# Two transformer layers on one core: norms shared by two engines, the experts' loads and logits moved into their norm, the second local tile projected before the first one's turn

### What does this kernel compute?

```python
h = _layernorm(x) * (1 + ca) + sa                     # norm 1
x = x + ga * L0_attn(h)                               # 4 x 1024 tokens, 16 heads of 8, causal, relative bias, + bo
h = _layernorm(x) * (1 + cb) + sb                     # norm 2
x = x + gb * L0_ffn(h)                                # 8 experts, the best 2 of them, LoRA of rank 16
h = _layernorm(x) * (1 + ca) + sa                     # norm 3 (layer 1's own columns)
x = x + ga * L1_attn(h)                               # 16 heads of 64, causal by a penalty of -50
h = _layernorm(x) * (1 + cb) + sb                     # norm 4
x = x + gb * L1_ffn(h)                                # 2 x (token shift, local attention, gated MLP)

# L0_ffn
scores = softmax(xf @ Wg.T); w, idx = top_k(scores, 2); w = w / w.sum()
h1 = xf W1 + (xf A1) B1 + b1;  h3 = xf W3 + (xf A3) B3 + b3
g = silu(h1) * h3;  y_e = g W2 + (g A2) B2 + b2;  y = sum_e gates_e * y_e
```

### What was edited?

- The four norms: each of the eight halves has its own PSUM bank (seven in turn). VectorE normalises two tiles of a half and ScalarE the other two; the evictions alternate between them. In norm 4 ScalarE normalises all tiles and VectorE does all evictions. The loops are unrolled.
- The addition of the gated output bias to x moves from norm 1 (VectorE) to the start of attention 0 (GpSimd).
- The scaling of w_q by -0.125 on GpSimd goes; ScalarE applies it where it evicts the projections of attention 1.
- The experts' loads are issued in norm 2, and TensorE computes the logits there, a half at a time, with h as the stationary operand, so that no turn of the logits follows. The LoRA factors lie at partitions 0, 32 and 64.
- In the experts' front six of the twelve merges' products go ahead of the turn of the gates, over six banks instead of four; VectorE makes the low parts of h for two chunks only, and GpSimd the others in the chunk loop.
- In local attention the projection of tile 1 goes ahead of the turn of tile 0, with the order of ScalarE and VectorE to match.

```diff
+        offset = ctx.enter_context(nc.sbuf_tensor(tag + "offset", [P, TILES], F32))
+        xn = ctx.enter_context(nc.sbuf_tensor(tag + "xn", [P, TILES, DIM], F32))
+        stats_done, var_done, std_done, rstd_done, turned = map(sem, ("stats", "var", "std", "rstd", "turned"))
+        xn_by_dve, xn_by_act, taken_by_dve, taken_by_act = map(sem, ("xn_by_dve", "xn_by_act", "taken_by_dve", "taken_by_act"))
         s_cols, c_cols = g.mod_cols[:, layer, 3 * which, :], g.mod_cols[:, layer, 3 * which + 1, :]
+        bank = lambda i: g.ps[:, i % 7, :]
+
+        def vector_tiles(i):
+            return () if shift else (4 * i, 4 * i + 1)
+
+        def scalar_tiles(i):
+            return tuple(t for t in range(4 * i, 4 * i + 4) if t not in vector_tiles(i))
+
+        def vector_takes(i):
+            return shift or i % 2 == 1
+
+        def wait_taken(pe, i):
+
+            if vector_takes(i):
+                pe.wait_ge(taken_by_dve, len([n for n in range(i + 1) if vector_takes(n)]))
+            else:
+                pe.wait_ge(taken_by_act, len([n for n in range(i + 1) if not vector_takes(n)]))
...
+                dve.scalar_tensor_tensor(offset[:], mv[:, :, 0], -1.0, rstd[:], ALU.mult, ALU.mult).then_inc(rstd_done, 1)
+
+                def take(i):
+                    b, t0 = i // 2, i % 2 * BANK
+                    dve.wait_ge(turned, i + 1)
+                    if shift:
+                        for rows, lag in ((TOP, 0), (LOW, 1)):
+                            last = dve.tensor_scalar(g.zA[rows, b, t0 + lag:t0 + lag + BANK], bank(i)[rows, :], c_cols[rows, b:b + 1],
+                                                     s_cols[rows, b:b + 1], ALU.mult, ALU.add)
+                    else:
+                        last = dve.tensor_scalar(g.hT[:, i * BANK:(i + 1) * BANK], bank(i), c_cols[:, b:b + 1], s_cols[:, b:b + 1],
+                                                 ALU.mult, ALU.add)
+                    last.then_inc(taken_by_dve, 1)
+
+                for i in range(HALVES + 2):
+                    if i < HALVES and vector_tiles(i):
+                        for t in vector_tiles(i):
+                            last = dve.tensor_scalar(xn[:, t, :], g.x[:, t, :], mv[:, t, 0:1], rstd[:, t:t + 1], ALU.subtract, ALU.mult)
+                        last.then_inc(xn_by_dve, 1)
+                    if i >= 2 and vector_takes(i - 2):
+                        take(i - 2)
 
             @block.scalar
             def _(act):
                 act.wait_ge(var_done, 2)
                 act.activation(std[:], std[:], ACT.Sqrt).then_inc(std_done, 1)
+                act.wait_ge(rstd_done, 2)
+
+                def take(i):
+                    b = i // 2
+                    act.wait_ge(turned, i + 1)
+                    act.activation(g.hT[:, i * BANK:(i + 1) * BANK], bank(i), ACT.Identity, bias=s_cols[:, b:b + 1],
+                                   scale=c_cols[:, b:b + 1]).then_inc(taken_by_act, 1)
+
+                for i in range(HALVES + 2):
+                    if i < HALVES:
+                        for t in scalar_tiles(i):
+                            last = act.activation(xn[:, t, :], g.x[:, t, :], ACT.Identity, bias=offset[:, t:t + 1], scale=rstd[:, t:t + 1])
+                        last.then_inc(xn_by_act, 1)
+                    if i >= 2 and not vector_takes(i - 2):
+                        take(i - 2)
                 if shift:
                     ahead.round_up(act)
-                with act.Fori(0, BATCH) as b:
-                    for half in range(2):
-                        act.wait_ge(turned, 2 * b + half + 3)
-                        for rows in (TOP, LOW) if shift else (slice(0, P),):
-                            dst = shifted(g.zA, rows, b, half * BANK, BANK) if shift else \
-                                g.hT[:, ds(b * SEQ + half * BANK, BANK)]
-                            last = act.activation(dst, g.ps[rows, half, :], ACT.Identity, bias=s_cols[rows, ds(b, 1)],
-                                                  scale=c_cols[rows, ds(b, 1)])
-                        last.then_inc(evacuated, 1)
 
             @block.tensor
             def _(pe):
-                pe.sem_inc(turned, 2)
-                pe.sem_inc(evacuated, 2)
-                with pe.Fori(0, BATCH) as b:
-                    for half in range(2):
-                        pe.wait_ge(xn_done, 2 * b + half + 1)
-                        pe.wait_ge(evacuated, 2 * b + half + 1)
-                        for t in range(4):
-                            last = pe.transpose(g.ps[:, half, t * P:(t + 1) * P], xn[:, 4 * half + t, :], g.ident[:])
-                        last.then_inc(turned, 1)
+                for i in range(HALVES):
+                    if vector_tiles(i):
+                        pe.wait_ge(xn_by_dve, i + 1)
+                    pe.wait_ge(xn_by_act, i + 1)
+                    if i >= 7:
+                        wait_taken(pe, i - 7)
+                    for t in range(4):
+                        last = pe.transpose(bank(i)[:, t * P:(t + 1) * P], xn[:, 4 * i + t, :], g.ident[:])
+                    last.then_inc(turned, 1)
+                    if which == 1 and layer == 0 and i >= 2:
+                        wait_taken(pe, i - 2)
+                        ahead.logits_of(pe, i - 2)
+                if which == 1 and layer == 0:
+                    for i in (HALVES - 2, HALVES - 1):
+                        wait_taken(pe, i)
+                        ahead.logits_of(pe, i)
...
+                for b in range(BATCH):
+                    rows = g.x[:, b * TB:(b + 1) * TB, :]
+                    pool.tensor_tensor(rows, rows, g.ga_bo[:, b:b + 1, :].to_broadcast([P, TB, DIM]), ALU.add).then_inc(bo_added, 1)
...
-        pool.wait_ge(self.w_in, 64)
-        pool.tensor_scalar(self.w_q[:], self.w_q[:], -0.125, None, ALU.mult).then_inc(self.ready, 1)
...
+                    scale = -0.125 if n < 2 else 1.0
+                    act.activation(part_of(J, n, 0), split_bank(n), ACT.Copy, scale=scale)
                     if m >= 2:
                         act.wait_ge(lo_done, m - 1)
-                    act.activation(whole[m % 2][:], split_bank(n), ACT.Copy).then_inc(whole_done, 1)
+                    act.activation(whole[m % 2][:], split_bank(n), ACT.Copy, scale=scale).then_inc(whole_done, 1)
...
+    def load(self, sp):
+        g = self.g
+        sp.dma_start(self.w_gate[:], g.w_gate).then_inc(self.gate_in, 16)
+        sp.dma_start(self.iota[:], g.iota).then_inc(self.loaded, 16)
+        for n in range(2):
+            rows = slice(32 * n, 32 * n + RANK)
+            sp.dma_start(self.left[rows, 0:EXPERTS * DIM], g.lora_a[:, n].rearrange("r e d -> r (e d)")).then_inc(self.loaded, 16)
+            sp.dma_start(self.right[rows, :], g.lora_b[:, n].rearrange("r e h -> r (e h)")).then_inc(self.loaded, 16)
+        rows = slice(64, 64 + RANK)
+        sp.dma_start(self.left[rows, :], g.lora_a2.rearrange("r e h -> r (e h)")).then_inc(self.loaded, 16)
+        sp.dma_start(self.right[rows, 0:EXPERTS * DIM], g.lora_b2.rearrange("r e d -> r (e d)")).then_inc(self.loaded, 16)
+        for dst, src in ((self.w1, g.w1), (self.w3, g.w3), (self.w2, g.w2), (self.b13, g.b13), (self.b2, g.b2)):
+            sp.dma_start(dst[:], src).then_inc(self.loaded, 16)
+
+    def prepare(self, pool):
+        pool.wait_ge(self.loaded, 16 * 12)
+
+    def logits_of(self, pe, i):
+
+        pe.wait_ge(self.gate_in, 16)
+        for t in range(4 * i, 4 * i + 4):
+            mm = pe.matmul(self.g.ps[:, 7, t * EXPERTS:(t + 1) * EXPERTS], self.g.hT[:, t * P:(t + 1) * P], self.w_gate[:],
+                           start=True, stop=True)
+        mm.then_inc(self.logit_mm, 1)
...
-                for c in range(CHUNKS):
-                    if c >= 2:
-                        pe.wait_ge(logit_out, c - 1)
-                    pe.matmul(g.ps[0:EXPERTS, 6 + c % 2, :], w_gate[:], g.hT[:, c * BANK:(c + 1) * BANK], start=True,
-                              stop=True).then_inc(logit_mm, 1)
-                pe.wait_ge(logit_out, CHUNKS)
-                for t in range(TILES):
-                    mm = pe.transpose(g.ps[:, 6, t * EXPERTS:(t + 1) * EXPERTS], logits_T[:, t * P:(t + 1) * P],
-                                      g.ident[0:EXPERTS, 0:EXPERTS])
-                mm.then_inc(turn_done, 1)
...
+                for n in range(6):
+                    merge(n, *merges[n])
                 pe.wait_ge(route, 7)
                 for c in range(CHUNKS):
                     if c >= 2:
                         pe.wait_ge(gate_out, c - 1)
                     for t in range(4):
-                        mm = pe.transpose(g.ps[0:EXPERTS, 4 + c % 2, t * P:(t + 1) * P], gates[:, 4 * c + t, :], g.ident[:])
+                        mm = pe.transpose(g.ps[0:EXPERTS, 6 + c % 2, t * P:(t + 1) * P], gates[:, 4 * c + t, :], g.ident[:])
                     mm.then_inc(gate_turned, 1)
+                for n in range(6, len(merges)):
+                    merge(n, *merges[n])
```

(88 more changed lines are left out.)

50 lines of the change are left out of this document (16 added, 34 removed).

### What does the profiler show before the change?

The page is one execution under the profiler, slowest core; times in us unless marked ns, Lnnn a source line. Parts: engine busy times, 40 slices in busy tenths (PEclk is TensorE's granted clock), DMA queues, the critical chain, the costliest instruction groups (busy, mean ns, idle before and its releaser), DMA issues. The chain is left out here.

```text
span 3691.1 us, 89989 instructions
## 1 busy us (share of the span) xinstructions
PE 3281.7 (89%) x35144; PEld 2206.6 (60%) x35144; DVE 2748.0 (74%) x5830; ACT 2094.8 (57%) x4211; POOL 1259.3 (34%) x871
## 2 busy tenths in 40 slices
PE   5799999969997999999999999999489998698888
PEld 3455555537886565666566655655377774477763
DVE  4567777725556888888888888888578887587767
ACT  2255565543332666666666666666366665466654
POOL 0000000001000334433343334433388883587760
PEclk7689999878998999999999999999699999899999
DMA  3201000010000222222222222222100000000000
GB/s 104 97 18 27 18 24 21 10 41 1 0 0 23 51 56 56 52 51 53 57 53 51 52 56 55 51 50 56 36 1 2 0 0 30 1 2 2 2 7 23
DMA packets 315528, 119.07 MB, mean 32 GB/s; under 512 B 290595, under 2 KB 304555, under 8 KB 314476
## 3 DMA queue, kind: packets, MB, share of 16 engines
q1 hardware_dynamic: 315164, 113.97, 12.1%
HBM read 36.23 MB, written 10.53 MB: 13 GB/s over the span
## 5 line engine op out<-in xcount | busy, mean ns | idle before, releaser
L1019 DVE CUSTOM_DVE_ANT_0 ps<-ps,a_later 128x1024 f32<-128x1024 f32 x512 | 625.5, 1222 | 196.0 <-PE ps L931 195.5
L1049 ACT ACTIVATE a_probs<-ps,a_row_min 128x1024 f32<-128x1024 f32 x512 | 573.0, 1119 | 332.4 <-DVE a_row_min L1019 332.3
L1025 DVE STREAM_TRANSPOSE a_probs<-a_probs 128x1024 f32<-128x1024 f32 x512 | 635.5, 1241 | 1.7 <-ACT a_probs L1049 1.6
L931 PE MATMUL ps<-a_k_part,a_q_part 64*128 64x512 f32 x3072 | 488.7, 426 | 44.7 <-ACT a_probs L1049 44.0
L968 PE MATMUL ps<-a_probs,a_v_all 32*64 32x256 f32 x16384 | 508.8, 381 | 12.2 <-issue 10.6
L742 ACT ACTIVATE a_probs_T<-ps 128x512 f32<-128x512 f32 x576 | 312.5, 595 | 266.6 <-PE ps L596 224.1
L968 PEld LDWEIGHTS ps<-a_probs,a_v_all 32*64 32x64 f32 x16384 | 353.3, 131 | 149.2 <-issue 94.0
L896 POOL TENSOR_TENSOR a_q_part<-a_whole,a_q_part 128x512 fp32r<-128x512 f32 x128 | 161.4, 1282 | 820.3 <-ACT a_whole L1058 820.3
L931 PEld LDWEIGHTS ps<-a_k_part,a_q_part 64*128 64x128 f32 x3072 | 254.4, 186 | 269.5 <-issue 156.6
L684 DVE TENSOR_REDUCE a_maxima<-ps 128x1 f32<-128x512 f32 (+3 forms) x512 | 246.2, 502 | 135.7 <-PE ps L568 135.6
L1740 ACT ACTIVATE t_probs<-ps,t_minus_max,t_inv_norm 128x192 f32<-128x192 f32 x512 | 254.7, 507 | 68.3 <-DVE t_minus_max L1828 63.7
(11 more groups left out here) (228 smaller groups left out, 6560.4 us busy)
## 6 DMA issues: line engine op xcount, KB each, us to landing
a_v_all<-a_v_own SPq DMA_DIRECT2D x1024, 64.0 KB, 2.1
qk_dram<-pj_part SPq DMA_DIRECT2D x16, 512.0 KB, 3.5
a_q_rows<-qk_dram SPq DMA_DIRECT2D x192, 32.0 KB
a_k_rows<-qk_dram SPq DMA_DIRECT2D x192, 32.0 KB
mirrored<-bias_dram SPq DMA_DIRECT2D x2, 2048.0 KB
a_w_raw<-in_w_out SPq DMA_DIRECT2D x128, 32.0 KB, 2.2
e_w<-in_w SPq DMA_DIRECT2D x3, 1024.0 KB
x<-in_x_in SPq DMA_DIRECT2D x4, 512.0 KB, 6.3
```

The lines of the kernel that those rows point to most:

```text
L931: mm = pe.matmul(score_bank(k, c), q_parts[J % 2][of_q][rows, w * P:(w + 1) * P], k_parts[J % 2][of_k][rows, :], start=(m == 0), stop=(m = ...
L1019: dve.tensor_tensor_reduce(out=two, in0=two, in1=later[:, at:at + SEQ], scale=1.0, scalar=3e38, op0=ALU.add, op1=ALU.min, accum_out=row_mi ...
L1025: dve.transpose(own, own).then_inc(turned, 1)
L1049: act.activation(probs[J % 2][:, w, :], two, ACT.Exp, bias=row_min[:, slot:slot + 1], scale=-1.0, accum_out=row_sum[:, J % 2, w:w + 1]).th ...
```

### What were the times without the change?

| | before |
|---|---|
| time, median of 3 | 3680.96 us (3677.3 to 3681.61) |
| profiled execution | 3692.86 us, span 3691.1 us |
| busy: TensorE / VectorE / ScalarE / GpSimd | 3281.7 (89%) / 2748.0 (74%) / 2094.8 (57%) / 1259.3 us (34%) |
| norm 1, first normalised tile to end of VectorE's work | 62.10 to 76.06 us |
| norm 2, first normalised tile to last eviction | 791.96 to 804.13 us |
| experts' front, its first rounding of h | from 804.85 us |
| routing on VectorE, logits to gates | 832.39 to 842.30 us |
| turn of the gates, first transpose to last eviction | 856.99 to 863.96 us |
| norm 3, GpSimd's scaling of w_q | 1181.29 to 1186.66 us |
| norm 4, first normalised tile; first rounding of local attention | 2632.04, 2653.81 us |
| local attention, rotation of tile 0 done on VectorE | 2662.44 us |

### What was expected?

Barriers and short serial chains were taken to set the time at the stages' fronts, where the change acts. Terms of 31 + 7 + 4.5 + 5 + 9.5 = 57 us gave 3625; predicted 3626 us, 3613 to 3643 in 8 of 10 cases.

### Faster or slower?

The edit saved 0.87% of the run time.

| | before | changed |
|---|---|---|
| first comparison, median | 3684.57 us (3677.3 to 3703.13, 8 executions) | 3657.61 us (3641.98 to 3666.12, 8 executions) |
| ratio, 95% interval | | 0.9913 [0.9888, 0.9938] |
| the same two kernels in a later comparison | 3689.46 us (17 executions) | 3642.93 us (3631.9 to 3658.06, 4 executions) |
| ratio, 95% interval | | 0.9869 [0.984, 0.9897] |
| profiled execution, span | 3691.1 us | 3664.4 us |

The change makes the kernel faster by about 1%: 27 us in the first comparison, 47 us in the second.

A forecast was written before the change was run, and what follows sets the result against it.

The forecast's parts named there:

- the sum: Whole kernel: 31 (experts' front) + 7 (norm 3) + 4.5 (norm 1) + 5 (norm 4) + 9.5 (local attention) = 57 us saved.
- the logits, computed in norm 2: Experts' front: logits in PSUM near 804, not at VectorE at 832.4; first expert matmul near 834, not 864.9; 31 us saved.
- The rest of the step: Experts' front after the logits: routing keeps 10 us, gates' turn takes 7, weights' low parts on GpSimd 9.94.
- Norm 3, sharing its tiles between VectorE and ScalarE and dropping GpSimd's scaling of w_q, 7 us: Norm 3's tail of 16.8 us: eight halves take 7.7, with fill and drain about 10; 7 us saved.
- Norm 1's stretch: First norm: loses four additions of 1.23 us and saves 4 to 5 us.
- Norm 4, with all tiles on ScalarE and all evictions on VectorE, 5 us: Fourth norm, where GpSimd still prepares tables: about 5 us saved.
- Local attention, the second tile's projection ahead of the first one's turn, 10 us in two layers: Local attention: projection could start some 9 us earlier; waits for keys and one rounding leave about 5 us per layer.
- gains there should reach the end nearly whole: Fronts of the stages, not the long loops: time saved there should shorten the kernel by nearly as much.
- The strongest opposite case: Kernel near 3700 us if both attentions got a lower clock or GpSimd's new work held VectorE up in long loops.

### Why was the prediction wrong, and where it was right?

The forecast was 3626 us (3613 to 3643); the kernel took 3657.6 us, against 3684.6 before. A gain of 57 us was added up (off the given median of 3681.0 that makes 3624 us, and not the 3625 of the text), and 27 were measured. Of the 30 that are missing, 8.5 are terms of the sum that came out smaller, and some 21.5 were lost in three loops that the sum took to be of fixed length (22 in the first pair of traces).

**The main cause of the measured outcome** is the shorter norm 2 and experts' front: 82.9 us before, 60.3 after, in both pairs of traces (22.5 saved, of 48.5 in all stretches of fixed length). With the experts' part alone put back as before that stretch took 82.0 us and the kernel 3685.7 us, against 3701.0 for the kernel before on the same chip: ratio 0.9959, where the whole change has 0.9913 and 0.9869. The experts' loads are now issued with norm 2's statistics and not 23 us after their start (782.07 to 804.82 in the trace of before), and TensorE no longer waits 16 us for them at the head of the front (804.8 to 820.9).

**The step that failed on the size: the logits, computed in norm 2, "are in PSUM when the norm ends, near 804", 31 us.** That is 22 us after the start of norm 2's statistics; 30.7 were measured (801.50 to 832.2). The forecast let the logits run for nothing in the norm. They became its bottleneck: TensorE turned one half (128x512) and computed the logits of another in every 2.45 us, most of it weight loads, at a granted clock of 0.50 throughout, and the tail of norm 2, from its first normalised tile, grew from 12.2 to 21.1 us. With the logits taken out of the shared norm the tail took 10.0 us. The sum had 31 us and the traces show 22.5. The rest of the step held: from the copy of the logits to the first expert matmul 28.4 us were measured and 30 forecast.

**Norm 3, sharing its tiles between VectorE and ScalarE and dropping GpSimd's scaling of w_q, 7 us: right.** The tail took 16.8 us and takes 10.0. VectorE's first eight tiles went from 6.84 to 2.14 us once the scaling was gone. The Trainium skill (SBUF — State Buffer, "Who interferes with whom") says that only the port pair shared by VectorE and GpSimd causes contention, as an exclusive lock. The trace agrees: VectorE's first tile began at 1181.49 us, while the scaling ran, and took 5.25 us, until just after the end of the scaling (1186.66). Norm 1's stretch saved 3.7 and 4.2 us in the two pairs, where 4 to 5 were forecast.

**Norm 4, with all tiles on ScalarE and all evictions on VectorE, 5 us: too much.** 2.25 us were measured. ScalarE took 12.42 us for its 32 tiles (388 ns each) and VectorE 13.34 us for its sixteen evictions of 64x512 (0.83 us each), until 2637.2. The end of the block came later still: ScalarE's rounding of the weights now runs behind its tiles, so GpSimd's low part of the weights came only at 2634.9 to 2638.3 us, and the tables behind it ended the block at 2640.0.

**Local attention, the second tile's projection ahead of the first one's turn, 10 us in two layers (9.5 in the sum): right, and a little low.** 6.5 and 5.5 us were measured. The projection filled the wait for the turn, as forecast.

**The step that failed most: "gains there should reach the end nearly whole", with a range of 30 us.** The stretches of fixed length saved 48.5 and 50.1 us in two pairs of traces against 57 forecast, so most of the mechanism held, but the medians moved by 27 and 47 us. Attention 0 and the two local loops don't have a fixed length. In the first pair they took 22 us more in the changed kernel, 23.4 of it in attention 0, at a mean granted clock of 0.85 against 0.89; in the second pair 19. Both of these traces of the changed kernel were the slowest of their comparison; by the means of all executions it gained 32 and 43 us, 16 and 7 less than its fixed stretches. The same 4608 matmuls of attention 0 took 647.8 to 682.2 us in ten profiled executions, with a mean granted clock of 0.90 down to 0.83. The kernel before, unchanged, ran from 3673.08 to 3715.59 us on one chip. The forecast took the one trace of before, with 651.8 us, as that stage's length, and its range allowed for no other draw and for no loss.

The strongest opposite case, a lower clock through both attentions or GpSimd's new work holding VectorE up in the loops, came true in one part only. Attention 0 was granted less. Attention 1 took 1415.6 us before and after, and the experts' loop, where GpSimd's new subtractions run, 306.7 before and 306.5 and 307.7 after. GpSimd's additions of the bias alone didn't lengthen attention 0: it took 647.8 us with them. In the changed kernel with 3.7 us of scratch work in norm 1, so that attention 0 started as late as before, it took 682.2 us. The new norm 1 alone made the kernel faster (ratio 0.9972), but attention 0 took 647.8 to 657.4 us in the five traces with the old norm 1 and 658.5 to 682.2 in the five with the new one.

That the clock of these loops varies by itself is shown, and so most of the distance between the two medians may be luck. A part of the loss is probably not luck: the changed kernel in both comparisons, and with norm 1 put back, norm 1 lengthened or the experts' part put back, gained 7 to 17 us less than its fixed stretches save, and the kernels with one part of the change 5 to 9 more. No run shows which parts together cost this or by what mechanism; that cause stays open.

### What carries over to other kernels?

Sum up a change over the stages of fixed length, trace against trace: here that sum came out as 48.5 and 50.1 us in two pairs, while the medians said 27 and 47. It tells what the change does in those stages, and not what the kernel gains: set it beside the mean of many executions, and take a difference that keeps its sign over several variants for more than noise. Ask of every stage at the throttled clock how much its length varies in the kernel before, and put that into the range.

Work that is moved into a stage to hide a load wait has to be costed on the engine that takes it, at the clock granted there: 11 us of logits moved into a norm of 10 to 12 us made TensorE its bottleneck, and what was gained ahead of the routing is the load wait (16 us) and 2 us of sharing.

### What did the runs show of the hardware that wasn't expected?

- The granted clock of TensorE stayed at 0.50, its level of 1.2 GHz, through the 21.15 us of norm 2 from its first normalised tile, in which TensorE was busy for 19.98 with turns and the logits' products of 8 columns. With the logits taken out, the same stretch had a mean of 0.74 (6.29 us busy of 9.96), and norm 3, with turns only, 0.79 (5.99 of 9.96). TensorE had been idle for 12.2 us ahead of norm 2's turns and for 14.6 ahead of norm 3's.
- Attention 0, the same instructions with TensorE busy for 95% of it, was granted a mean of 0.83 to 0.90 from one execution to the next, and once a stretch of 160 us at 0.81 where the other trace of that pair has 0.95. Its first 220 us were alike in that pair.
- Attention 1 (granted 0.99) took 1414.8 to 1415.6 us in all ten traces: the spread lies in the stages that are granted less.
- VectorE's evictions from PSUM (0.83 us for 64x512) ran back to back for 13.34 us while GpSimd worked for 5.0 of them, where VectorE's normalisations from SBUF had been held from 2.28 to 6.84 us.
